# Key and value projections of 24 pairs computed in earlier layers, projections behind the turns, copies ahead of exponentials, and L0a's closing work on GpSimd

**Trace summary.** The page is one execution under the profiler, slowest core; times in us unless marked ns, Lnnn a source line. Parts: engine busy times, 40 slices in busy tenths (PEclk is TensorE's granted clock), DMA queues, the critical chain, the costliest instruction groups (busy, mean ns, idle before and its releaser), DMA issues. The chain is left out here.

```text
span 2575.5 us, 49162 instructions
## 1 busy us (share of the span) xinstructions
PE 2189.4 (85%) x16557; PEld 1646.0 (64%) x16557; DVE 1549.2 (60%) x4233; ACT 1184.8 (46%) x3486; POOL 793.8 (31%) x1459
## 2 busy tenths in 40 slices
PE   5989799997795899799997899699956999993497
PEld 4666577775563577688675666588834777773264
DVE  3777566664435566677355677588855666664523
ACT  2767465663222555122575777422211665650132
POOL 2111355432561233233211666200000333330254
PEclk9999899998897999899798899799976999995698
DMA  5000000001112000000100000000020000000012
GB/s 180 2 1 1 1 4 3 5 6 68 35 48 88 1 2 1 1 1 1 31 3 2 1 2 2 1 1 1 1 98 0 1 5 3 6 5 2 13 42 78
DMA packets 28311, 48.26 MB, mean 19 GB/s; under 512 B 4785, under 2 KB 21633, under 8 KB 26817
## 3 DMA queue, kind: packets, MB, share of 16 engines
q1 hardware_dynamic: 22948, 34.63, 4.0%
q0 software_dynamic: 5120, 10.50, 1.3%
HBM read 36.72 MB, written 8.42 MB: 18 GB/s over the span
## 5 line engine op out<-in xcount | busy, mean ns | idle before, releaser
L742 POOL TENSOR_SCALAR prob<-prob,share 128x256 f32<-128x256 f32 x640 | 294.0, 478 | 485.8 <-DVE share L2193 485.8
L958 ACT ACTIVATE prob<-psS,peak 128x256 f32<-128x256 f32 x640 | 294.4, 472 | 247.6 <-DVE peak L2169 247.6
L1188 PE MATMUL psT<-ident,prob 128*128 128x128 f32 x2048 | 295.8, 287 | 0.1
L1188 PEld LDWEIGHTS psT<-ident,prob 128*128 128x128 f32 x2048 | 231.2, 145 | 91.5 <-issue 75.8
L2169 DVE TENSOR_REDUCE peak<-psS 128x2 f32<-128x512 f32 x320 | 206.1, 686 | 130.0 <-PE psS L1327 130.0
L673 POOL TENSOR_TENSOR rstd<-ve,mhalf 128x2 f32<-128x2 f32 x104 | 72.6, 698 | 686.3 <-DVE ve L1800 686.2
L1327 PE MATMUL psS<-qz 64*128 64x256 f32 x1280 | 181.9, 403 | 8.8 <-ACT prob L958 8.8
L2200 DVE COPY probT<-psT 128x512 f32<-128x512 f32 x160 | 110.6, 691 | 64.6 <-PE psT L1188 64.6
L865 ACT ACTIVATE probT<-psT 128x512 f32<-128x512 f32 x240 | 143.8, 599 | 11.3 <-PE psT L1188 10.6
L1327 PEld LDWEIGHTS psS<-qz 64*128 64x128 f32 x1280 | 110.5, 186 | 43.2 <-issue 24.3
L958 ACT ACTIVATION_READ_ACCUMULATOR prob<-psS,peak 128x1 f32 x640 | 129.9, 203 | 0.0
(11 more groups left out here) (536 smaller groups left out, 5382.0 us busy)
## 6 DMA issues: line engine op xcount, KB each, us to landing
wA<-in_L0f_up SPq DMA_DIRECT2D x1, 2048.0 KB, 16.8
wA<-in_L0f_down SPq DMA_DIRECT2D x1, 2048.0 KB, 21.1
wA<-in_L0f_b SPq DMA_DIRECT2D x1, 2048.0 KB, 7.2
wA<-in_L3f_gate SPq DMA_DIRECT2D x1, 2048.0 KB, 7.9
wA<-in_L3f_up SPq DMA_DIRECT2D x1, 2048.0 KB, 12.4
wA<-in_L3f_down SPq DMA_DIRECT2D x1, 2048.0 KB, 16.1
wB<-in_L1f_w SPq DMA_DIRECT2D x3, 512.0 KB, 8.6
wA<-in_L2f_gate SPq DMA_DIRECT2D x1, 1152.0 KB, 5.2
```

The source lines that it names most:

```text
L742: ins = g_.tensor_scalar(z, z, share[:, 2 * (g % 2) + i, t:t + 1], 1.0, ALU.mult, ALU.mult)
L958: ins = a_.activation(prob[:, 2 * (g % 2) + i, 256 * t:256 * t + 256], psS[i][:, 256 * t:256 * t + 256], ACT.Exp, bias=peak[:, i, t:t + 1] ...
L1188: return nc.tensor.transpose(out_, in_, ident[:, :])
```

**Timings so far.**

| | before |
|---|---|
| measured time, median of 3 (range) | 2574.66 us (2574.34 to 2577.91) |
| profiled execution, its own time / span | 2577.21 us / 2575.5 us |
| granted clock of the matrix engine, mean | 0.909 |
| busy PE / PEld | 2189.4 us (85%) / 1646.0 us (64%) |
| busy DVE / ACT / POOL | 1549.2 us (60%) / 1184.8 us (46%) / 793.8 us (31%) |

**Task.**

```python
# L0a: 16 heads of 8; after softmax a relative table is added, and the result is normalized
attn = softmax(einsum('bhqd,bhkd->bhqk', q, k) * scale) + rel_bias
out = einsum('bhqk,bhkd->bhqd', attn, v)            # then (out - mu) / sqrt(var + 1e-3) * gamma + beta
# L0x, L1x, L3x: cross attention, heads of 64 (16, 8 and 16 heads); context has 96 features
q = x @ Wq; k = context @ Wk; v = context @ Wv
out = softmax(q @ k.T * 0.125) @ v @ Wo + bo
# L2a: 16 heads of 8 in a window of 64; L2x: cross attention, 16 heads of 8
# L3a: softmax over the 8 features of q and k; context = k.T @ v; out = q @ context * D_inv + q
# L0f, L3f: experts, chosen per token; L1f, L2f: other expert layers; L1a: a gated recurrence
x = x + L0a(ln(x)); x = x + L0x(ln(x), ctx); x = x + L0f(ln(x))
x = x + L1a(ln(x)); x = x + L1x(ln(x), ctx); x = x + L1f(ln(x))
x = x + L2a(ln(x)); x = x + L2x(ln(x), ctx); x = x + L2f(ln(x))
x = x + L3a(ln(x)); x = x + L3x(ln(x), ctx); x = x + L3f(ln(x))
```

**Modification.** Four parts. In layers with heads of 64 the matrix engine does the projections at the end of a step, behind the turns; ACT copies the turned probabilities before it copies the projections, and DVE copies the values last. In layers with heads of 8 ACT copies the turned probabilities (odd halves), or the result (even halves), ahead of the exponentials. In L0a the addition of the relative part, the normalization of the result, the residual sum and the centering move from DVE to POOL. Keys and values of the first 24 pairs of L1x and of L3x are projected earlier, into the weight region wA: those of L1x in the closing part of L0f, those of L3x in L3a, three for each batch. The weights of L2f and L3f, which go into wA, are therefore loaded after pair 24 of L1x and of L3x.

```diff
-FREED_BY = {"L1f": "L0x", "L3x": "L1f", "L2f": "L0f", "L3f": "L2f"}
+FREED_BY = {"L1f": "L0x", "L3x": "L1f", "L2f": "L1x", "L3f": "L3x"}
+EARLY = 24
+EARLY_FOR = {"L0f": "L1x", "L3a": "L3x"}
...
+        def early_pair(n):
+            return W["wA"][:, 512 * n:512 * n + 512]
...
# SP: weights of L2f and L3f
+                if prev in early0:
+                    sp.wait_ge(s_pair_pv, pair0[prev] + EARLY)
+                else:
+                    sp.wait_ge(s_side_done, moved[(prev, ("tail", B - 1))])
...
# POOL: new for L0a (the same work is taken out of DVE)
+            def add_relative(b):
+                pool.wait_ge(s_norm, quad0["L0a"] + 4 * (b + 1))
...
+                for t in range(T):
+                    o = o_sb[:, b % 2, P * t:P * t + P].rearrange("p (h d) -> p h d", d=8)
+                    ins = g.tensor_tensor(o, o, rel_out[:, t, :, b, :], ALU.add)
+                ins.then_inc(s_rel_added, 1)
+            def scale_rows(b):
...
+                for t in range(T):
+                    ins = g.tensor_scalar(o_res[:, t, :], o_sb[:, b % 2, P * t:P * t + P], mv[:, t, 0:1], rstd[:, t:t + 1],
+                                          ALU.subtract, ALU.mult)
...
+                g.tensor_tensor(o_res[:, :, :], o_res[:, :, :], over_t("gamma"), ALU.mult).then_inc(s_scaled_rows, 1)
+                done(2)
+                g.tensor_tensor(o_res[:, :, :], o_res[:, :, :], over_t("beta"), ALU.add).then_inc(s_scaled_rows, 1)
+                done(3)
+                xt = x[:, T * b:T * b + T, :]
+                g.tensor_tensor(xt, xt, o_res[:, :, :], ALU.add).then_inc(s_xadd, 1)
+            def center_rows(b):
...
+                for t in range(T):
+                    ins = g.tensor_scalar(xn[:, t, :], x[:, T * b + t, :], mv[:, t, 0:1], rstd[:, t:t + 1],
+                                          ALU.subtract, ALU.mult)
+                ins.then_inc(s_xn, 1)
...
# ACT
+            def keep_early(layer, n):
+                e = early0[layer] + n
+                act.wait_ge(s_early_full, e + 1)
+                copy(early_pair(n), psO[n % 2][:, :]).then_inc(s_early_done, 1)
...
# ACT, heads of 64
-                    moves(layer, s, late=False)
                     if 0 <= s < NP:
...
                         copy(probT[:, 0, :], psT[0][:, :]).then_inc(s_pair_t0, 1)
+                    moves(layer, s, late=False)
...
# ACT, heads of 8
                     moves(layer, m - 1)
-                    if 0 <= m + 1 < NH:
-                        exponentials(m + 1, 0)
                     z = m - LAG
...
+                    if z % 2:
+                        if 0 <= z < NH:
+                            first_turned(z)
+                        if 0 <= m + 1 < NH:
+                            exponentials(m + 1, 0)
+                            exponentials(m + 1, 1)
+                    else:
+                        if 0 <= z // 2 - 1 < NH // 2:
+                            result_copy(z // 2 - 1)
+                        if 0 <= m + 1 < NH:
+                            exponentials(m + 1, 0)
+                        if 0 <= z < NH:
+                            first_turned(z)
+                        if 0 <= m + 1 < NH:
+                            exponentials(m + 1, 1)
...
# ACT, closing part of L0f (PE has project_early in the same places)
+                        if layer == "L0f":
+                            for n in range(8):
+                                keep_early("L1x", n)
                         for n in range(-1, B * len(FFN[layer]["chunks"]) + 4):
                             moves(layer, n)
+                            if layer == "L0f" and n >= 8 and n % 8 == 3:
+                                keep_early("L1x", n // 8 * 2 + 6)
+                                keep_early("L1x", n // 8 * 2 + 7)
...
# ACT, L3a, behind the exponentials and value copies of batch b+1
+                        if 0 <= b < B:
+                            for i in range(3):
+                                keep_early("L3x", 3 * b + i)
                         moves(layer, b)
...
# PE
+            def project_early(layer, n):
+                e, J = early0[layer] + n, ATT[layer]["H"] // 2
+                b, at = n // J, 128 * (n % J)
...
+                if n >= 2:
+                    pe.wait_ge(s_early_done, e - 1)
+                m = psO[n % 2]
+                mm(m[:, 0:256], w(layer, "wk")[:, at:at + 128], ctxT[:, S * b:S * b + S], start=True, stop=True)
+                for kt in range(2):
+                    ins = mm(m[:, 256 + P * kt:384 + P * kt], ctxT[:, S * b + P * kt:S * b + P * kt + P], w(layer, "wv")[:, at:at + 128],
+                             start=True, stop=True)
+                ins.then_inc(s_early_full, 1)
...
# PE, heads of 64
                         scores(s + 1)
-                    fills(layer, s, late=False)
                     if 0 <= s - 1 < NP:
                         weigh(s - 1)
                     if 0 <= s < NP:
                         turn(s)
+                    fills(layer, s, late=False)
                     fills(layer, s, late=True)
...
# PE, L3a
                             project(b + 1)
                         if b < B:
+                            for i in range(3):
+                                project_early("L3x", 3 * b + i)
                             pe.wait_ge(s_sm3, T * (b + 1))
...
# DVE, heads of 64: the copy of the values, now behind the second turned copy and left out for early pairs
-                    if -AHEAD <= s < NP - AHEAD:
...
+                    if -AHEAD <= s < NP - AHEAD and not early(layer, s + AHEAD):
```

More of the change, by code:

```diff
@@ L151, in side_schedule @@
                         put(layer, b * J + p - AHEAD, ("qk", b, p))
-                        put(layer, b * J + p - AHEAD, ("v", b, p))
+                        if layer not in EARLY_FOR.values() or b * J + p >= EARLY:
+                            put(layer, b * J + p - AHEAD, ("v", b, p))
                     put(layer, (b + 1) * J + 2, ("wo", b))
@@ L234, in build @@
             n_exp += B * len(FFN[l]["chunks"])
+    early = lambda layer, n: layer in EARLY_FOR.values() and n < EARLY
+    early0 = {l: EARLY * i for i, l in enumerate(EARLY_FOR.values())}
     wide_v = [k for k in order if k[1][0] == "v" and ATT[k[0]]["dh"] == 64]
@@ L382, in build, with k_pair, v_pair @@
         set_of = lambda z: ((psS[0], psS[1]), (psT[0], psT[1]))[z % 2]
+        def early_pair(n):
+            return W["wA"][:, 512 * n:512 * n + 512]
         def q_pair(g):
             return qz[:, 512 * (g % RING):512 * (g % RING) + 256]
[L387 to L391, removed]
+        def k_pair(layer, n):
+            g = pair0[layer] + n
+            return early_pair(n)[:, 0:256] if early(layer, n) else qz[:, 512 * (g % RING) + 256:512 * (g % RING) + 512]
+        def v_pair(layer, n):
+            g = pair0[layer] + n
+            return early_pair(n)[:, 256:512] if early(layer, n) else v_sb[:, 256 * (g % RING):256 * (g % RING) + 256]
         def out_pair(b, p):
@@ L449, in build @@
         s_vevict = sem("s_vevict")
+        s_early_full = sem("s_early_full")
+        s_early_done = sem("s_early_done")
         s_pair_qk = sem("s_pair_qk")
@@ L479, in build @@
         s_xn = sem("s_xn")
+        s_rel_added = sem("s_rel_added")
+        s_scaled_rows = sem("s_scaled_rows")
         s_hfull = sem("s_hfull")
@@ L587, in _, with keep_rows @@
                         sp.dma_start(bias_raw[part:part + 1, :], d["rows"]).then_inc(s_load["bias"], 16)
-            def keep_rows(layer):
+            def keep_rows(layer, batches=range(B)):
                 kept_view = d["kept_" + layer].rearrange("(n p) d -> p n d", p=P)
-                for b in range(B):
+                for b in batches:
                     sp.wait_ge(s_xn, B * LAYERS.index(layer) + b + 1)
@@ L608, in _ @@
                 prev = FREED_BY[l]
-                if prev == "L0f":
+                if l == "L2f":
                     bring_back("L0f")
-                sp.wait_ge(s_side_done, moved[(prev, ("tail", B - 1))])
+                if l == "L3f":
+                    keep_rows("L3f", range(0, 2))
+                if prev in early0:
+                    sp.wait_ge(s_pair_pv, pair0[prev] + EARLY)
+                else:
+                    sp.wait_ge(s_side_done, moved[(prev, ("tail", B - 1))])
                 for k in WEIGHTS:
@@ L616, in _ @@
             o_view = out.rearrange("(n p) d -> p n d", p=P)
-            keep_rows("L3f")
+            keep_rows("L3f", range(2, B))
             bring_back("L3f")
@@ L714, in clip_half @@
                     ins.then_inc(s_half_clip, 1)
+            def add_relative(b):
+                pool.wait_ge(s_norm, quad0["L0a"] + 4 * (b + 1))
+                if b == 0:
+                    pool.wait_ge(s_side_done, moved[("L0a", ("relout", 1, 1))])
+                    pool.wait_ge(s_load["vec"], 32)
+                for t in range(T):
[3 more added lines that the diff above has]
+            def scale_rows(b):
```

(117 more changed lines are left out.)

**After the run.** Run time went down by 2.4%.

| | before | changed |
|---|---|---|
| measured time, median (range) | 2575.51 us (2574.34 to 2577.91, 4 runs) | 2514.15 us (2508.93 to 2519.26, 4 runs) |
| ratio, with its 95% interval | | 0.9761 [0.9739, 0.9782] |
| profiled execution, its own time / span | 2577.21 / 2575.5 us | 2515.02 / 2513.1 us |
| granted clock of the matrix engine, mean | 0.909 | 0.923 |

The kernel became 61.4 us faster. To see where, both traces were cut at the layers. The cut is the last copy of the turned normalized rows into xTs, the next layer's input; a layer's time is the difference of two such copies (for L3f, up to the end of the span).

What follows compares the result with a forecast made beforehand. It took the matrix engine to bound layers with heads of 64, and to wait for the normalized result in those of 8. Sum: 2574.7 - 39 - 1 - 16 + 10 + 4 = 2532.7 us; predicted 2533, between 2497 and 2566.

Steps and rivals of the forecast that it cites:

- Early turns: First 24 pairs in each of two layers with heads of 64: turns of about 3.8 us, 39 us saved.
- Order of a step: Layers with heads of 64: moving all projections behind the turns shifts the order in a dense cycle, 1 us saved.
- Heads of 8: Copies ahead of exponentials bring the normalized result forward, closing work off the vector engine shortens L0a's queue: 16 us saved.
- L3a: Context product behind three early projections, the third waiting for a ScalarE copy: 1.2 us for each of 8 batches, 10 us added.
- L0f: L0f's tail gets 24 projections, largely in waits for returning rows: 4 us added.

**Why the prediction was right in direction and range, and where its steps missed.**

The forecast was 2533 us within 2497 to 2566; measured were 2514.15 us. The main cause of the outcome is the one it named first: projections of keys and values left the two layers in which the matrix engine had no free time. With them put back in place the kernel took 2548.1 us, 34 us more, with 19.0 us in L1x and 17.6 us in L3x. The second cause is L0a's closing work: with it put back on the vector engine the kernel took 2532.4 us, and L0a 20.6 us more. The kernel was some 20 us faster than forecast: by the layer times 10 us of that lie in L0f and L1a, 7 in the layers with heads of 8 and 3 in those with heads of 64, where an early turn's gain forecast too large and an order's gain forecast too small partly cancel.

- **Early turns.** It said: a turn of a pair has 0.97 us of key and value projections, but will fall only to about 3.8 us, where scores, maxima and exponentials bound it. Right: 4.61 us became 3.87, and the scores now wait 0.27 us for ScalarE. Forty-eight times 0.74 us are 35.5 us, against 39 forecast; in place again, the projections cost 36.6 us. The bound was read from the old timeline, 3.73 us from the start of the scores to the end of the last exponential; the new turn has the same 3.73 us, and the next scores start 0.14 us behind it.
- **Order of a step.** It gave 1 us to the projections' move behind the turns. That term was mis-sized: with the old order put back L0x and L3x took 6.3 and 2.3 us more. Its exact size stays open, since what precedes L0x counts too: L0x was 4.0 us shorter in the changed kernel than before, but 1.8 with L0a's closing work left on the vector engine, and 2.3 longer with the old order put back. The forecast took a matrix engine without gaps as one that cannot go faster. But the same matmuls took 4.42 instead of 4.61 us a turn in the new order, and 4.61 again in the old one. Some of it is given back: a side bank waits 0.4 us for ScalarE's copy of queries and keys once at each output product and once at each turn of the normalized rows, and a batch of 8 pairs comes out only 0.35 us shorter (40.83 to 40.48 us). In L1x, where a batch has only 4 pairs, the new order costs: with all projections in place a batch there took 21.05 us against 20.60 before, while L3x took 338.4 us against 342.0.
- **Heads of 8.** It said: the copies ahead of the exponentials and the closing work off the vector engine together bring 16 us. The sum was 23.0 us, so this term was mis-sized, and its first mechanism was not the one at work. With ScalarE's old order put back L0a took the same time, and L2a and L2x some 2.3 us more each; the closing work alone makes L0a's 18.8 us. In L2x the copies did not bring the normalized result forward (that wait rose from 7.6 to 8.8 us); they removed a wait of 5.2 us for the turned probabilities. A batch of L0a fell from 27.34 to 24.08 us. Two things did it. The matrix engine waited less for the normalized result, which stood in DVE's queue behind the closing work: over five batches 14.1 us before and 5.4 after, so 1.7 us a batch. And the granted clock no longer fell, 1.00 instead of 0.94: the same 208 matmuls kept the engine busy 22.90 instead of 24.53 us a batch, 1.6 us less. Together 3.3 us, which is the difference. The forecast counted the wait and overlooked the clock that fell with it.
- **POOL takes twice as long, and it does not matter.** What left DVE was busy 2.95 us a batch there and is busy 6.2 us on POOL. POOL is busy 9.76 of 24.08 us, and no wait of the matrix engine inside the layer names the moved work; DVE waits for it 1.0 us a batch. The price is paid once, at the end of L0a: there the matrix engine waits 10.9 us for the centered rows instead of 8.1, and the last interval between turned rows grew from 13.7 to 15.9 us.
- **L3a.** It said: the context product stands behind three early projections, the third of which waits for a copy of ScalarE, 10 us. Measured were 8.6 us. With two of the three copies taken between the exponentials, that wait vanished and L3a fell from 118.8 to 114.7 us. So the named wait is about half; most of the rest lies in the last batch, where no softmax covers the projections: with those copies moved they still stood 5.1 us ahead of the last context product, and that interval took 11.9 us against 8.6 before. That part was not foreseen.
- **L0f.** This step failed outright. It charged 4 us for 24 projections in L0f's closing part. In the traces they cost nothing: L0f took 168.4 to 170.0 us in five profiles with them, 170.5 and 170.3 without. They even helped the layer behind: L1a took 55.7 to 57.4 us with them and 59.4 without. In the profile of the change, L1a's first turns ran at a granted clock of 1.00 instead of 0.64, 14.29 us instead of 17.97; in four other profiles with early projections at 0.89, in 15.98 us. Without the early projections, and with no DMA moving either, the clock was 0.63 and the stretch 18.00 us. In the 18.66 us ahead of L1a the matrix engine was busy 4.79 us in the kernel before, at a granted clock of 0.50, the lower of its two levels, and 16.65 us in the changed one, at 0.91.

The early projections act on the clock as the Trainium skill tells it in "TensorE: Matmul & The Clock Gate", section "What's actually happening": the lower clock is the default state, and activity lifts it. The trace agrees: 0.64 behind a mostly idle stretch, 1.00 or 0.89 behind one filled with projections.

**What to carry to other kernels.**

Work that depends on none of the layers between can be moved out of a layer that one engine bounds into a layer where that engine waits; read the new bound of the shortened step from the trace first (here 3.87 us, not the 3.64 us of matrix work left). Where the moved work lands, look at what stands behind it in each engine's queue, the last turn included. Small work in the queue of an engine that feeds the bounding one can cost its wait and the clock that falls with it, so even an engine on which it takes twice as long can be the better place.

**What the runs showed of the hardware.**

- The order of matmuls changes their pace: with 128-column transposes followed by projections, instead of scores, the same matmuls of a turn took 4.42 us instead of 4.61, and 4.61 again with the old order put back, all at a granted clock of 1.00 and without a wait. Why was not tried.
- DVE's small operation on the variances (128x2) took 168 to 171 ns in all 104 cases before, and over 300 ns in six cases after, up to 463 ns, all in L0a and all inside operations of POOL; the mean over four batches there rose from 169 to 296 ns. The Trainium skill says in "SBUF — State Buffer", section "SBUF: two separate sides", that DVE and GpSimd share one port pair, and that of a GpSimd operation and a DVE operation that uses it (one in a two-port mode, or one with two SBUF inputs) whichever starts first holds it for the whole instruction. The trace fits that: the longest case ran while POOL worked through four operations of 0.46 us each. No run here shows whether this DVE operation used the shared pair, or tells the lock from other causes.
